# Attention on TensorE: the products with V of two units issued together

## The edit

The products are issued only behind the scores of odd units, and there for two units, one after the other. The scores, the order of the products among themselves, all tiles and all waits stay.

```diff
-                if unit - LEAD - LAG >= 0:
-                    products(unit - LEAD - LAG)
+                if unit - LEAD - LAG >= 0 and unit % 2:
+                    for back in (1, 0):
+                        products(unit - LEAD - LAG - back)
```

## The computation

```python
c_kv = x @ W_DKV
k = (c_kv @ W_UK).reshape(b, t, h, hd)
v = (c_kv @ W_UV).reshape(b, t, h, hd)
q = (x @ W_UQ).reshape(b, t, h, hd)
scores = jnp.einsum('bqhd,bkhd->bhqk', q, k) * scale
scores = jnp.where(causal, scores, -jnp.inf)
probs = jax.nn.softmax(scores, axis=-1)
ctx = jnp.einsum('bhqk,bkhd->bqhd', probs, v).reshape(b, t, d)
return ctx @ W_O
```

## Where the time went without the edit

| | |
|---|---|
| median of 3 runs | 1200.76 us |
| profiled execution, its own time | 1197.37 us |
| its span | 1195.6 us |
| PE busy | 1048.3 us (88%) |
| DVE busy | 782.2 us (65%) |
| ACT busy | 494.0 us (41%) |
| POOL busy | 386.1 us (32%) |
| window 200 to 500 us (attention): PE, DVE, ACT busy | 296.3, 271.5, 228.1 us |
| window 570 to 600 us (end of attention): PE, DVE, ACT busy | 25.5, 3.3, 24.3 us |
| probability score matmuls | 768, 241.2 us |
| product matmuls | 1536, 163.3 us |

### One profiled run, no edit

The page is one execution under the profiler, slowest core; times in us unless marked ns, Lnnn a source line. Parts: engine busy times, 40 slices in busy tenths (PEclk is TensorE's granted clock), DMA queues, the critical chain, the costliest instruction groups (busy, mean ns, idle before and its releaser), DMA issues. The chain is left out here.

```text
span 1195.6 us, 19608 instructions
## 1 busy us (share of the span) xinstructions
PE 1048.3 (88%) x5364; PEld 538.1 (45%) x5365; DVE 782.2 (65%) x2352; ACT 494.0 (41%) x1043; POOL 386.1 (32%) x721
## 2 busy tenths in 40 slices
PE   6898399999999999999865762499999999999995
PEld 2344023333333333333245652266666666666663
DVE  5665399989989998999126874155555555555552
ACT  2334037777777777777821231122222222222221
POOL 2223613333333333333230567122222222222222
PEclk9888569999999999999988875699999999999998
DMA  2664983665555534530038773122232222222222
GB/s 84 206 199 162 207 169 98 131 140 140 119 117 117 117 82 97 97 69 20 21 102 279 243 245 133 49 36 47 48 48 45 44 44 44 45 48 46 44 46 26
DMA packets 102396, 121.22 MB, mean 101 GB/s; under 512 B 26352, under 2 KB 81776, under 8 KB 102320
## 3 DMA queue, kind: packets, MB, share of 16 engines
q1 hardware_dynamic: 89024, 102.55, 33.7%
q0 software_dynamic: 13296, 17.77, 8.9%
HBM read 70.27 MB, written 49.63 MB: 100 GB/s over the span
## 5 line engine op out<-in xcount | busy, mean ns | idle before, releaser
L640 ACT ACTIVATE b_prob<-b_prob_ps 128x512 f32<-128x512 f32 (+3 forms) x768 | 319.7, 503 | 100.0 <-PE b_prob_ps L684 96.5
L596 DVE CUSTOM_DVE_ANT_0 b_max_ps<-b_max_ps,b_mask_max 128x256 f32<-128x256 f32 (+3 forms) x512 | 245.7, 500 | 49.1 <-PE b_max_ps L666 49.0
L666 PE MATMUL b_max_ps<-b_k_st,b_q_st 96*128 96x512 bf16 (+3 forms) x768 | 248.9, 345 | 25.0 <-DMA b_k_st<-k_parts 22.0
L684 PE MATMUL b_prob_ps<-b_q_st,b_k_st 99*128 99x512 bf16 (+3 forms) x768 | 241.2, 330 | 10.2 <-ACT b_prob L640 8.9
L554 POOL TENSOR_SCALAR_AFFINE_SELECT b_prob<-b_prob 128x128 f32<-128x128 f32 x512 | 141.8, 292 | 310.4 <-ACT b_prob L640 297.3
L1354 POOL DMA_INDIRECT out_dram<-e_y,e_token x71 | 110.1, 1551 | 326.2 <-DVE e_y L1408 310.4
L599 DVE TENSOR_REDUCE b_neg_max<-b_max_ps 128x1 f32<-128x512 f32 x256 | 176.0, 687 | 9.4 <-PE b_max_ps L666 8.0
L705 PE MATMUL b_acc_ps<-b_prob,b_v_aug 128*32 128x512 f32 (+3 forms) x1536 | 163.3, 498 | 0.0
L666 PEld LDWEIGHTS b_max_ps<-b_k_st,b_q_st 96*128 96x128 bf16 x768 | 74.8, 99 | 179.7 <-DVE b_neg_max L596 68.7
L1461 PE MATMUL e_g_ps<-w_sb,e_rowsT 128*128 x284 | 135.5, 600 | 0.4 <-issue 0.4
L1461 PE MATMUL e_a_ps<-w_sb,e_rowsT 128*128 x284 | 134.1, 595 | 0.0
(11 more groups left out here) (164 smaller groups left out, 1062.0 us busy)
## 6 DMA issues: line engine op xcount, KB each, us to landing
w_sb<-in_L_ffn_W SPq DMA_DIRECT2D x11, 1024.0 KB, 11.8
e_rows<-slot_rows SPq DMA_DIRECT2D x72, 129.0 KB, 2.1
ctx_cols<-b_ctx_out SPq DMA_DIRECT2D x16, 512.0 KB
q_parts<-a_part_q SPq DMA_DIRECT2D x8, 768.0 KB, 3.8
k_parts<-a_part_k SPq DMA_DIRECT2D x8, 768.0 KB, 4.2
b_q_st<-q_parts SPq DMA_DIRECT2D x16, 384.0 KB, 5.0
b_k_st<-k_parts SPq DMA_DIRECT2D x16, 384.0 KB, 7.7
a_x<-in_L_attn_x SPq DMA_DIRECT2D x8, 512.0 KB, 6.3
```

The lines of the kernel that those rows point to most:

```text
L596: nc.vector.tensor_tensor_reduce(scores, scores, mask_max[:, HALF - width:HALF], -1.0, -MASKED, ALU.add, ALU.min, to).then_inc(max_done, 1)
L640: nc.scalar.activation(prob[n % NP][:, 0:width], prob_ps[n % NS][:, 0:width], ACT.Exp, scale=SCALE).then_inc(prob_ok, 1)
L666: nc.tensor.matmul(out[:, 0:width], q_st[g % RING][0:STACK, h, i * P:(i + 1) * P], k_st[g % RING][0:STACK, h, half * HALF:half * HALF + wi ...
L684: nc.tensor.matmul(prob_ps[n % NS][:, 0:width], k_st[g % RING][0:MAXROWS, h, j * P:(j + 1) * P], q_st[g % RING][0:MAXROWS, h, q0:q0 + widt ...
```

## A guess before measuring

It took attention's pace as set by TensorE, VectorE and ScalarE coupled through four max-score and three probability-score banks. A loss of 16 us over 96 pairs plus some 2 us in the tail gave 1218 us, range 1197 to 1235.

## Measured

Change in run time: +0.83%.

The kernel with the change took 1214.38 us (median, 1207.02 to 1218.74) against 1202.2 us for the kernel before in the same comparison: ratio 1.0083, 95% interval 1.0047 to 1.0119. That is 0.8% slower, with 1 outside the interval.

The account below looks back on a forecast made before the run.

Parts of the forecast that it names:

- What is saved: For a pair of units: one entry from scores to products and perhaps some filling, 0.25 us at most.
- the entry: Passing from scores to products, needed once less for a pair of units: 0.11 us saved.
- the filling: In the joined product burst, the second product can follow on the first: perhaps 0.15 us saved for a pair.
- The pair that the sum was worked out on: Attention pair with products at 320.88 before: joined products would end at 324.85 instead of near 324.71, 0.14 us lost.
- the start of its exponentials: In the worked pair, the first exponential was taken to start at 319.86, as in the trace of before.
- The step that the eighth probability score follows on the fifth exponential: In the worked pair, the eighth score needs the bank freed then, starting 0.17 us later, at 322.68; products at 323.0.
- ScalarE's three banks: Banks of probability scores in attention: the run of eight score pairs waits for exponentials, 0.53 us each, to free them.
- VectorE's four: Banks of max scores in attention: pairs with 512-wide maxima meet the same limit at VectorE; no separate size given.
- The mean loss per pair: Over the 96 pairs of units in attention: 0.17 us lost per pair as a mean, 16 us in all.
- The end of attention: The tail, where only ScalarE sets the pace: some 2 us more.
- the half sentence on 512-wide maxima: Attention pairs with 512-wide maxima meet the same bank limit at VectorE, while others lose less; no separate size given.
- The bank waits were there already and are only regrouped: Rival for attention: the saved 0.25 us counts in most pairs; half of 96 x 0.25 gives 1189 us; faster 0.14.

## Afterwards

### Why the prediction was right, and where it was not

The main cause of the slowdown: with the products put behind the scores of the second unit, TensorE issues eight max scores (the score matmuls whose row maxima VectorE takes) in one run, and only four banks hold them. In the pair of units right behind the transpose of the row maxima all eight are 512 columns wide and cost VectorE 0.6 us each, so TensorE stands before it can begin the products: 3.37 us pass from the pair's first score to its products, against 2.52 us where the maxima are half as wide. This pair grew from 4.41 to 5.01 us in each group of 27.46 us. With the change everywhere but in this pair a group took 27.44 us (kernel 1202.99 us, ratio 1.002); with the change in this pair alone 27.99 us (1209.0 us, ratio 1.0054). With the maxima of this pair halved in width the changed kernel's pair took 4.16 us and the unchanged kernel's 4.40. The other pair with eight 512-wide maxima does not stall on them: its probability scores are 512 wide too and stretch the run of scores to 3.62 us (326.46 to 330.08), which gives VectorE the time.

- Direction. The forecast was slower, because a run of eight scores outruns the banks, and so it was.
- What is saved. The forecast gave 0.11 us for passing from scores to products once instead of twice (the entry) and 0.15 us for the second product following directly on the first (the filling). In the trace two 512-wide products together take 1.85 us (330.08 to 331.93), against twice 0.99 to 1.00 us apart: 0.14 us, as estimated; the entry still costs 0.10 us and is paid once a pair. Where TensorE waits for neither engine's banks this shows as a gain: 0.24 us in the pair behind the transpose once its maxima are halved in width.
- The pair that the sum was worked out on, the one with 512-wide scores throughout, in which ScalarE also copies out the finished context, failed: forecast 0.14 us lost, measured 0.44 us gained (5.91 to 5.47 us). The step that failed is the start of its exponentials. It was taken from the trace of before, 1.05 us after the pair's first score (318.81 to 319.86), since ScalarE came in with a backlog: its context copy could start only 0.57 us after that score, behind older exponentials. In the changed kernel the copy starts 0.13 us after the score (326.46 to 326.59) and the exponentials 0.64 us after it (326.46 to 327.10), for ScalarE has worked most of its backlog off during the double burst. Before, then after:

```profile
318.81 0.39 PE L666 MATMUL b_max_ps<-b_k_st,b_q_st 96*128 96x512 bf16 x1
...
319.38 0.63 ACT L614 ACTIVATE b_ctx_out<-b_acc_ps 128x512 f32<-128x512 f32 x1
...
324.72 0.28 PE L666 MATMUL b_max_ps<-b_k_st,b_q_st 96*128 96x256 bf16 x1
```

```profile
326.46 0.39 PE L666 MATMUL b_max_ps<-b_k_st,b_q_st 96*128 96x512 bf16 x1
326.59 0.66 ACT L614 ACTIVATE b_ctx_out<-b_acc_ps 128x512 f32<-128x512 f32 x1
...
327.10 4.07 ACT L640 ACTIVATE b_prob<-b_prob_ps 128x512 f32<-128x512 f32 x8
...
329.76 0.39 PE L684 MATMUL b_prob_ps<-b_q_st,b_k_st 99*128 99x512 bf16 x1
...
330.08 1.92 PE L705 MATMUL b_acc_ps<-b_prob,b_v_aug 128*32 128x512 f32 x16
...
331.93 0.28 PE L666 MATMUL b_max_ps<-b_k_st,b_q_st 96*128 96x256 bf16 x1
```

  The step that the eighth probability score follows on the fifth exponential, which frees its bank, held: that score, at 329.76, began 0.12 us after the fifth exponential (327.10 + 5 x 0.51 = 329.65), where the forecast had 0.17. But it came 3.30 us into the pair, where the forecast had 3.87 (322.68 - 318.81). Of these 0.57 us, 0.41 are the earlier start, 0.11 the five exponentials at 0.51 us each in place of 0.53, and 0.05 the shorter step to the score.
- Which banks. The forecast made ScalarE's three banks the main price and named VectorE's four only beside them. ScalarE's banks do cost: the waits of TensorE's loads for it rose from 35.8 to 74.2 us between 200 and 540 us, three pairs grew by 0.11, 0.27 and 0.15 us, and with exponentials of half width the difference of the groups fell from 0.54 to -0.02 us and the same three pairs changed by -0.30, -0.24 and +0.02 us with the merging. But in the five pairs outside the one behind the transpose this cost only cancelled what the merging gained. What was left over came from VectorE.
- Size. The mean loss per pair was taken as 0.17 us, 16 us over 96 pairs; measured 0.54 / 6 = 0.09 us a pair, 8.1 us over the groups. That term was mis-sized by two. The end of attention was put at 2 us more, for ScalarE, and took 1.9 us more, but 1.6 us of that are one pair of products at a granted clock of 0.53, which the forecast did not have. Together 10.0 us against 18 forecast; the medians, 1202.2 and 1214.38 us, lie 12.2 us apart, the spread of the clock included. The time lay in the range, in part by luck: the pair behind the sum gained time, and the one that carries the loss was only touched on, in the half sentence on 512-wide maxima.
- "The bank waits were there already and are only regrouped", the case for a faster kernel, holds only in part: waits for VectorE fell from 43.7 + 30.9 to 19.1 + 25.2 us between 200 and 540 us while those for ScalarE rose from 35.8 to 74.2. In two pairs the regrouping wins, in the one behind the transpose it makes a new wait.
- The end of attention. With the products merged everywhere it took 35.18 us against 33.30, and 1.6 of the 1.9 us are the lower clock. With the pair behind the transpose left apart it took 33.77 us at a granted clock of 1.00, 0.5 us more than before, and with the merging in that pair alone 33.05 us. So the merging itself costs some 0.3 to 0.5 us there, net of what it saves; with exponentials of half width it won 1.0 us (30.76 to 29.76 us), so ScalarE's banks have their part in it. Why the clock fell was not tested: just before, the kernel that kept 1.00 was as busy, 2.70 of 3.62 us against 2.68 of 3.60.

### What to carry to other kernels

Work of one engine that separates the runs of scores also gives the consumers time to free their banks. Before joining two such pieces, count for each stage how many tiles the run issues, how many banks hold them and how long the consumer takes for one: the join pays while the run's own length covers the time in which the banks come free, and costs where it doesn't. Here one stage in six cost more than the whole change, so a change like this is best decided stage by stage; and a backlog read from the old trace must not be carried into the new order, since the longer burst itself drains it. A few microseconds at one end of a phase should be checked against the granted clock before they are put down to a wait.

The Trainium skill, page "Perfetto Trace Analysis", section "Matmul Optimizations", advises to execute matmuls back-to-back in batches. The traces do not bear it out here: the granted clock was 1.00 from 200 to 600 us in either order, so nothing was to be won from it, the batch of eight scores cost 0.60 us in the pair behind the transpose, and the one stretch with a lower clock at the end of attention, 0.53 from 608.1 to 611.6 us, is in the kernel with the larger batches. The same page, section "Optimizing Tensor Performance", has matmul groups rotate through PSUM banks so that their evacuation overlaps the next matmuls; the trace agrees as far as the run is long enough: with four banks and 0.6 us for each maximum, a run of eight that needs 3.62 us for itself overlapped, and one that needs 2.52 us did not fully.

### What the runs showed of the hardware

Two products of four heads side by side on the 32-column groups take less time in a row than apart: 1.85 us for two 512-wide ones, with 1.00 us for one. The mean granted TensorE clock of the phase behind attention differed in otherwise identical work, 0.72 and 0.65 in the two traces compared, and that phase took 150.58 and 157.76 us; over the whole program the means of single runs of the kernel before lay between 0.910 and 0.921 and their spans between 1194.9 and 1208.0 us. At the end of attention one pair of products took 3.44 us at a granted clock of 0.53 and 1.86 us at 1.00.

The Trainium skill, page "TensorE: Matmul & The Clock Gate", section "Part 1: The HAM clock gate", says that the engine runs at one of two rates, 1.2 or 2.4 GHz, and that activity sets which; the traces agree, with a granted clock of 0.50 in the last windows before the experts, where TensorE idles, and 1.00 from 200 to 600 us, where it was busy for 390 of 400 us in the kernel after. What made the same work fall on the slower rate more often in one execution than in another was not tested, and the 3.5 us at 0.53 stand behind a stretch in which TensorE was no less busy than in the kernel that kept 1.00.
